# Dealing the units of row maxima and keys to five places within each score tile of a two-layer attention kernel

## The edit

Each tile now has five places for units: 0 within its first half of scores (after the second of the four matmuls; first-layer tiles alone), 1 between the halves, 2 within the second half, 3 behind the halves and ahead of the values of the tile before, 4 behind these. The units that `spread` has picked for a tile are dealt to the places by a list of turns, and sorted. A full second-layer tile with four units has two at place 3 and two at place 4. ScalarE and VectorE take the units in the same order. The room of the second phase is 26 in place of 24, and some events are a tile earlier or later: the shift ahead of the second layer's first tile, for one, stands at tile 24 of the first phase in place of 25, and the maxima that it needs start at 19 in place of 18.

```diff
-ROOM0, ROOM1 = 50, 24
+ROOM0, ROOM1 = 50, 26
+TURNS0 = (3, 4, 1, 0, 2, 3, 4, 1)
+TURNS1 = (3, 4, 3, 4)
...
-def spread(events, queues, room, inside):
+def spread(events, queues, room, turns):
...
-        out.append((filled[:inside], here + filled[inside:]))
+        places = sorted(turns[i % len(turns)] for i in range(len(filled)))
+        within = tuple([u for u, at in zip(filled, places) if at == i] for i in range(4))
+        out.append((within, here + [u for u, at in zip(filled, places) if at == 4]))
...
-    ev[25].append(("shift1", n, 0))
+    ev[24].append(("shift1", n, 0))
...
-    rest = [(0, early), (18, late), (18, more)]
-    ev = spread(ev, rest, ROOM0, 3)
+    rest = [(0, early), (19, late), (19, more)]
+    ev = spread(ev, rest, ROOM0, TURNS0)
...
-    ev[3] += [("wo0", new)]
-    ev[7] += [("xnT1", new)]
-    ev[8] += [("up", new, 0)]
-    ev[9] += [("up", new, 1)]
-    ev[11] += [("ffn", new)]
+    ev[4] += [("wo0", new)]
+    ev[8] += [("xnT1", new)]
+    ev[9] += [("up", new, 0)]
+    ev[10] += [("up", new, 1)]
+    ev[12] += [("ffn", new)]
...
-    ev[51] += [("shift0", ahead, 0)]
+    ev[50] += [("shift0", ahead, 0)]
...
-    ev = spread(ev, queues, ROOM1, 0)
+    ev = spread(ev, queues, ROOM1, TURNS1)
...
                     mm(o, ctx_hi[:, cb, keys], q0_lo[:, heads, :], start=False, stop=False)
+                    for u in middle:
+                        piece(u)
                     mm(o, ctx_lo[:, cb, keys], q0_hi[:, heads, :], start=False, stop=False)
...
                 if tile:
-                    half_scores(tile, 0)
-                for u in inside:
-                    piece(u)
-                if tile and HALVES[SEQ[tile]] == 2:
-                    half_scores(tile, 1)
+                    half_scores(tile, 0, inside[0])
+                    for u in inside[1]:
+                        piece(u)
+                    if HALVES[SEQ[tile]] == 2:
+                        half_scores(tile, 1, inside[2])
+                    for u in inside[3]:
+                        piece(u)
...
                 if behind:
                     values(behind)
```

More of the change, by code:

```diff
@@ L88, in maxima @@
     return [(f"max{layer}", m, g, i) for i in range(32)] if 0 <= m < B else []
+NOWHERE = ([], [], [], [])
 def prologue():
@@ L95, in prologue @@
         work += [("max0", 0, 0, i) for i in range(32 * c // C, 32 * (c + 1) // C)]
-    return [(None, [], work + [("shift0", 0, 0)])]
+    return [(None, NOWHERE, work + [("shift0", 0, 0)])]
 def first_phase(n):
@@ L136, in first_phase @@
         if 13 <= t < 13 + G1 and 0 <= last < B:
-            steps += [(("s3", last, t - 13, c), [], []) for c in range(2)]
+            steps += [(("s3", last, t - 13, c), NOWHERE, []) for c in range(2)]
     assert not early and not late
@@ L189 @@
 STEPS = program()
-PIECES = [u for _, inside, behind in STEPS for u in inside + behind]
+PIECES = [u for _, inside, behind in STEPS for u in sum(inside, []) + behind]
 assert len(set(PIECES)) == len(PIECES)
@@ L577, in two_heads, with half_scores @@
                 ins.then_inc(ring_ready, 1)
-            def half_scores(tile, half):
+            def half_scores(tile, half, middle=()):
                 layer, m, g, c = tile
@@ L597, in half_scores @@
                 elif layer == "s1":
+                    assert not middle
                     n = ROWS[c]
@@ L812, in _ @@
                 if tile:
-                    half_scores(tile, 0)
-                for u in inside:
-                    piece(u)
-                if tile and HALVES[SEQ[tile]] == 2:
-                    half_scores(tile, 1)
+                    half_scores(tile, 0, inside[0])
[5 more added lines that the diff above has]
+                        piece(u)
+                else:
+                    for u in sum(inside, []):
+                        piece(u)
                 if behind:
@@ L920, in _ @@
             for tile, inside, after in STEPS:
+                for u in inside[0]:
+                    piece(u)
                 if tile:
                     exps(tile, 0)
-                for u in inside:
+                for u in inside[1] + inside[2]:
                     piece(u)
@@ L926, in _ @@
                     exps(tile, 1)
-                for u in after:
+                for u in inside[3] + after:
                     piece(u)
@@ L1215, in _ @@
             for tile, inside, after in STEPS:
-                for u in inside + after:
+                for u in sum(inside, []) + after:
                     piece(u)
```

## The program it belongs to

```python
x = x + L0_xattn(layernorm(x), ctx)           # 8 heads of 64
x = x + L0_ffn(layernorm(x))                  # ternary weights, hidden 512
x = x + L1_xattn(layernorm(x), ctx, lens)     # 16 heads of 8, keys beyond lens masked
h = layernorm(x)
h = h + causal_attention(LN1(h))              # 16 heads of 8, 256 keys
x = x + h + token_moe(LN2(h))                 # 8 experts, top 2, weighted sum
# attention: softmax(q k^T * scale) v
```

## Where the time went without the edit

| what | us |
|---|---|
| median of 3 runs (range) | 5498.66 (5494.12 to 5501.49) |
| profiled execution: own time | 5487.69 |
| profiled execution: span | 5486.0 |
| TensorE busy | 4743.5 (86%) |
| VectorE busy | 3436.9 (63%) |
| ScalarE busy | 2436.1 (44%) |
| GpSimd busy | 1000.8 (18%) |
| mean granted clock of TensorE, share of full | 0.958 |

### One profiled run, no edit

One profiled execution on the slowest core, in us unless ns is written; L12 is line 12 of the kernel. 1 busy time (PEld: TensorE's weight loads), 2 busy tenths in 40 slices (PEclk: granted clock), 3 DMA queues, 4 the chain that ended last, 5 costly groups with the idle time before them and its releaser, 6 DMA issues. The chain is left out here.

```text
span 5486.0 us, 72330 instructions
## 1 busy us (share of the span) xinstructions
PE 4743.5 (86%) x27058; PEld 2820.5 (51%) x27058; DVE 3436.9 (63%) x7869; ACT 2436.1 (44%) x4500; POOL 1000.8 (18%) x476
## 2 busy tenths in 40 slices
PE   6898888888888888888888888888888888876999
PEld 4555545454544545454544545454544545443777
DVE  4456665666666665666666665656666665665776
ACT  2234353444434353444434353444434353434877
POOL 3231303021221303021221303021221303000000
PEclk9999999999999999999999999999999999977999
DMA  1000000000000000000000000000000000001000
GB/s 40 2 7 2 7 4 7 1 4 7 4 7 4 7 4 7 1 4 7 4 7 4 7 4 7 1 4 7 4 7 4 7 3 1 3 1 42 13 18 10
DMA packets 22789, 37.88 MB, mean 7 GB/s; under 512 B 2514, under 2 KB 17522, under 8 KB 22450
## 3 DMA queue, kind: packets, MB, share of 16 engines
q1 hardware_dynamic: 20018, 27.09, 1.4%
q0 software_dynamic: 1344, 4.20, 0.2%
q10 hardware_dynamic: 1088, 2.10, 0.1%
HBM read 27.09 MB, written 6.29 MB: 6 GB/s over the span
## 5 line engine op out<-in xcount | busy, mean ns | idle before, releaser
L839 ACT ACTIVATE probs<-st 123x512 f32<-123x512 f32 (+2 forms) x2688 | 1506.3, 598 | 2221.3 <-PE st L596 1145.9
L1084 DVE TENSOR_REDUCE mpart<-rg 128x1 f32<-128x400 f32 (+1 forms) x3072 | 1570.9, 568 | 494.2 <-PE rg L695 279.0
L503 POOL TENSOR_TENSOR prob_sum<-prob_sum,probs 123x1024 f32<-123x1024 f32 (+1 forms) x384 | 925.9, 2411 | 1573.2 <-ACT probs L839 1573.1
L695 PE MATMUL rg<-k,q 128*128 128x400 f32 (+1 forms) x2048 | 719.0, 422 | 211.7 <-ACT q L914 73.1
L599 PE MATMUL st<-q,k 128*123 128x512 f32 (+1 forms) x1664 | 576.4, 429 | 127.8 <-DVE q L1109 127.8
L695 PEld LDWEIGHTS rg<-k,q 128*128 128x128 f32 x2048 | 374.6, 195 | 526.0 <-DVE mpart L1084 208.7
L636 PE MATMUL av<-probs,v 123*9 123x256 f32 (+1 forms) x6656 | 536.5, 395 | 0.0
L693 PE MATMUL rg<-ctx_hi,q_hi 128*128 128x400 f32 (+1 forms) x1024 | 382.3, 427 | 128.4 <-DVE k L1075 92.8
L631 PE MATMUL av<-probs,v 123*64 123x256 f32 (+1 forms) x3328 | 472.0, 406 | 17.9 <-DVE att L1116 17.9
L599 PEld LDWEIGHTS st<-q,k 128*123 128x123 f32 (+1 forms) x1664 | 293.7, 192 | 233.5 <-DVE q L1109 147.4
L593 PE MATMUL st<-q_hi,ctx_hi 128*123 128x512 f32 (+1 forms) x832 | 394.2, 474 | 20.9 <-DVE neg_shift L1103 20.9
(11 more groups left out here) (232 smaller groups left out, 6879.5 us busy)
## 6 DMA issues: line engine op xcount, KB each, us to landing
scratch<-in_ctx SPq DMA_DIRECT2D x16, 799.5 KB
x_in<-in_x SPq DMA_DIRECT2D x16, 128.0 KB, 2.2
h_keep<-xnT_h SPq DMA_DIRECT2D x16, 128.0 KB, 1.7
x_keep<-xr SPq DMA_DIRECT2D x16, 128.0 KB, 1.8
h_raw<-h_keep SPq DMA_DIRECT2D x8, 256.0 KB, 3.0
w_raw<-in_w ACTq DMA_DIRECT2D x4, 512.0 KB, 8.4
w_raw<-in_w POOLq DMA_DIRECT2D x4, 512.0 KB, 11.9
acc<-x_keep SPq DMA_DIRECT2D x8, 256.0 KB, 2.7
```

The source lines that it names most:

```text
L503: e.tensor_tensor(prob_sum[0:n, g, :], prob_sum[0:n, g, :], probs[0:n, s % 2, :], ALU.add).then_inc(sum_done, 1)
L695: mm(o, q1[:, g, h, qs], k1[:, g, cols], start=True, stop=True).then_inc(ring_ready, 1)
L839: e.activation(probs[0:n, s % 2, half * 512:(half + 1) * 512], st[0:n, k % 3, :], ACT.Exp, scale=SCALE0 if layer == "s0" else SCALE1).then ...
L1084: e.tensor_reduce(held[:, hq, part:part + 1], bank[:, 0:MXW[part]], AX.X, ALU.max).then_inc(ring_dve, 1)
```

## On the chip

Faster: a run takes 7.1% less time than it did.

The changed kernel takes 5106.49 us (5105.21 to 5114.18) against 5497.26 us before on the same chip: a ratio of 0.9292, interval 0.9276 to 0.9308, so 391 us less. The forecast was 5310 us, with a range of 5180 to 5430 us.

A forecast was written before the change was run, and what follows sets the result against it. TensorE's in-order stream was taken as the bound, idling for VectorE and ScalarE to free banks or hand over shifts. Terms of 115, 60 and 48 us summed to 223, discounted to 190: 5310 us, range 5180 to 5430 us.

The forecast's parts named there:

- That the fourth maximum waits for a bank, and that two and two fit: Second-layer tiles: the fourth maximum waits for the first reduction, two either side of the values fit the ring; 115 us.
- pricing the first phase by TensorE's shown idle time: First-layer tiles: shorter runs of units should remove half of the maxima's 128.4 us of idle time, 60 us.
- Which unit holds the bank: Second-layer tiles: VectorE's reductions of the maxima hold the three banks, so the fourth maximum idles TensorE 0.31 us.
- The shift one tile earlier: Ahead of the second layer's first tile: waits of 127.8 us in all shrink by 3 us per element, 48 us.
- The discount of 33 us for waits that only move: Whole sum cut from 223 to 190 us: VectorE's queue gets denser and some waits move to its shifts and keys.
- The way to the other side, units inside a half that hold up the half: First-layer tiles: bank waits inside score halves cost 0.3 us in each of 416, giving 5620 us; slower had chance 0.09.

## Afterwards

### Why the prediction was right in direction and too small

**The main cause.** 301 of the 391 us come from dealing the units to several places: with the new room and events but the units at their old places the kernel took 5407.21 us, against 5106.49 with the new places. What helps is that runs of units are cut to about the length of the ring of three banks, with scores or values between the runs, during which banks come free. Dealing the second phase's units to two places brought 154 us (from 5407.21 to 5252.89); with all of them in one run ahead of the values 145 us of it were lost again, so it is the split and not the place that counts. With the first phase's units in their old runs of three and about five, 146 us were lost. With runs of three, two and about three in the first phase, 102 of those 146 came back. The room and the moved events bring the other 90 us together; the room and the moves were not run apart.

**That the fourth maximum waits for a bank, and that two and two fit: right.** A plain tile with four maxima went from 2.51 to 2.06 us, which is TensorE's own pace: with reductions of 64 columns it takes 2.06 as well. The term was put at 115 us, from 24 full tiles per element at the 0.3 us of idle time shown; the second phase's places brought 154. A plain tile in fact gained 0.45 us. The list of steps had only 18 tiles with four maxima, but other tiles gained too: two tiles with context units ahead of the maxima took together 6.8 us before the split and 5.1 after. The four tiles with a `v0` unit and four maxima hardly gained (3.23 and 3.15 us in the mean). So the term had too many tiles and too little for each; that the two errors offset each other in part is luck.

**The step that failed: pricing the first phase by TensorE's shown idle time.** Half of the idle time of 128.4 us ahead of the first layer's maxima, 60 us, was the first phase's term. Its places measured 146 us. Idle time shows only a part of what the waits cost: a full first-layer tile gained 0.50 us where 0.31 us of idle time stood. A matmul that waits for a bank can be hidden while the one ahead of it is still counted as busy: a pair whose second weight load waits 0.29 us is recorded as 0.93 us of work, and as 0.64 without the wait. Over the kernel idle time fell by 210 us and busy time by 164 us with the same 27058 matmuls; a part of the latter goes with the clock, which rose from 0.958 to 0.967 of full speed. The base was also too narrow: in the last tiles of the first phase the units are the second layer's maxima, which the profile shows as another group. But that is the smaller part. By the starts of the scores (mean of ten inner elements), the first phase's places took the first thirteen of its tiles, which hold the first layer's maxima and the keys, from 86.1 to 80.1 us, and the last thirteen from 80.2 to 78.3.

The Trainium skill has a related warning in Perfetto Trace Analysis, Identifying the Most-Contended Engine: the busy share of matmuls is no good measure of how close a kernel is to its limit, because matmuls are pipelined; the busy time of weight loads, beside the arithmetic done, serves better. The trace agrees that the two part ways: weight loads were busy 2820.5 us before and 2850.9 after, while matmul busy time lost 164 us.

**Which unit holds the bank: half right.** The prediction named the maxima's reductions for the second phase. With reductions cut to 64 of 400 columns the new places still brought 229 of 301 us (5211.56 against 4982.36). In a plain tile with four maxima the reduction was what held the bank: it fell from 2.51 to 2.17 us by the shorter reductions alone, 0.11 from its best. In tiles with other units it was not: a tile with two context units stayed at 3.4 us, and waits for banks held by query, feed-forward and context units, 34.0, 31.5 and 25.6 us, stayed exactly as they were. With these units moved behind the maxima, still in one run, their waits nearly vanished but waits for maxima grew, and the kernel gained at most 38 us, much of it with a higher clock. So it is the run's length against the bank's whole round trip, whoever empties it, rather than the reduction alone. How the 229 us divide between other units' copies, the fixed part of the round trip and gaps in TensorE's own stream that units now fill was not measured.

**The shift one tile earlier: right, and near its size.** The term was 48 us. With the schedule alone, which brought 90 us in all, waits of the second layer's scores for shifts fell by 95 us, from 127.8 to 33.2, of which 45.5 came back as a wait ahead of the second layer's values: 49 in the balance. Another 46 us came from a wait that the prediction had set aside as another cause: the second layer's maxima waited 73.1 us for ScalarE's copy of the queries, and 27.4 with the schedule alone, in which they start a tile later. Together that is near the 90 us; as the moves were not run apart, which of them brought which wait down is argued and not shown.

**The discount of 33 us for waits that only move: right in kind.** The wait of 45.5 us ahead of the second layer's values did arise, and it is inside the schedule's 90 us. It was small beside what the terms missed.

**The way to the other side, units inside a half that hold up the half: not seen.** Without the two places inside the halves the kernel was 44 us slower, though its runs were then longer too.

### What to carry to other kernels

Where units take turns in a ring of N banks on an engine that works in order, cut their runs to at most N and put other work between the runs; turning the order inside a long run only changes whose bank is waited for (at most 38 us here, against 301 for the places). Price such waits by the time from one tile to the next and by the idle time of the engine behind the ring (VectorE's idle time ahead of its reductions fell by 250 us), not by TensorE's idle time alone.

### What the runs showed of the hardware that was not expected

A bank's round trip has a large part that a shorter reduction doesn't touch. With reductions of 400 columns 1.12 us pass from the first matmul of a run to the fourth's weight load (2272.19 to 2273.31, old places); with 64 columns it is 0.76 us, of which the reduction is 0.20. In both, the first reduction starts 0.49 us after the first matmul (2272.19 to 2272.68, and 2173.63 to 2174.12). A reduction of 64 columns still takes 222 ns, where one of 400 takes 566: less than a sixth of the columns, two fifths of the time.
